# Perceiver attention on halves of TensorE's rows and columns, block attention on its diagonal blocks, and reciprocals taken before they are spread

**Trace summary.** How to read it: one execution, slowest core, us unless ns; L and a number is a source line. 1 busy time by engine, 2 the same in 40 slices (tenths; PEclk the granted TensorE clock), 3 DMA queues, 4 the chain that set the end, 5 groups by cost and what they waited for, 6 DMA issues and landing times. The chain is left out here.

```text
span 6284.9 us, 65373 instructions
## 1 busy us (share of the span) xinstructions
PE 3728.8 (59%) x19996; PEld 2506.9 (40%) x19996; DVE 3237.4 (52%) x10113; ACT 1185.0 (19%) x3247; POOL 699.3 (11%) x468
## 2 busy tenths in 40 slices
PE   4640111011005958995688685488799576868897
PEld 1210000000002537882588553276454353636675
DVE  1229999999993651113465576745300114734443
ACT  1100000000002621222100174433111010412221
POOL 0011221121210011001224000031000220000000
PEclk7875555555557878997676686588699687989999
DMA  1020110111000014441000000000000331000000
GB/s 57 31 74 16 32 32 17 31 32 32 16 17 27 3 59 175 167 167 34 7 0 7 10 3 18 1 8 6 34 0 0 113 93 20 2 12 2 2 0 28
DMA packets 233943, 218.26 MB, mean 35 GB/s; under 512 B 178928, under 2 KB 213657, under 8 KB 229210
## 3 DMA queue, kind: packets, MB, share of 16 engines
q1 hardware_dynamic: 219482, 115.67, 6.7%
q0 software_dynamic: 14208, 99.63, 4.5%
HBM read 172.26 MB, written 42.99 MB: 34 GB/s over the span
## 5 line engine op out<-in xcount | busy, mean ns | idle before, releaser
L3160 PE MATMUL psum<-L0s_read,L0s_pick 128*32 128x512 f32 x256 | 147.5, 742 | 1338.2 <-POOL L0s_read L3138 1338.2
L3160 PEld LDWEIGHTS psum<-L0s_read,L0s_pick 128*32 128x32 f32 x256 | 32.5, 133 | 1453.1 <-issue 1453.1
L3192 DVE TENSOR_TENSOR L0s_t<-L0s_hist,L0s_jin 128x64 f32<-128x64 f32 x1024 | 317.3, 310 | 90.1 <-POOL L0s_add L3129 27.9
L3193 DVE TENSOR_TENSOR L0s_t<-L0s_hist,L0s_jin 128x64 f32<-128x64 f32 x1024 | 318.6, 311 | 0.0
L2270 PE MATMUL psum<-L0f_xc,L0f_w 128*128 128x256 f32 x1344 | 299.5, 381 | 9.9 <-DMA L0f_w<-in_L_ffn_experts,L0f_experts 9.9
L3172 ACT ACTIVATE L0s_out<-psum 32x512 f32<-32x512 f32 x32 | 18.8, 587 | 1508.3 <-PE psum L3160 1508.3
L3199 DVE TENSOR_TENSOR L0s_t<-L0s_jin,L0s_ts 128x64 f32<-128x64 f32 x1024 | 296.6, 290 | 0.0
L3201 DVE TENSOR_TENSOR L0s_hist<-L0s_t 128x64 f32<-128x64 f32 x1024 | 256.6, 251 | 35.3
L2270 PEld LDWEIGHTS psum<-L0f_xc,L0f_w 128*128 128x128 f32 x1344 | 254.6, 191 | 44.3 <-issue 10.3
L3197 DVE TENSOR_TENSOR L0s_t<-L0s_t,L0s_add 128x64 f32<-128x64 f32 x1024 | 270.3, 264 | 0.0
L2312 DVE TENSOR_TENSOR L0f_inner_h<-psum,L0f_gated 128x256 f32<-128x256 f32 x168 | 71.4, 425 | 366.0 <-ACT L0f_gated L2290 365.9
(11 more groups left out here) (798 smaller groups left out, 8325.1 us busy)
## 6 DMA issues: line engine op xcount, KB each, us to landing
L2f_w<-in_L_ffn_eW POOLq DMA_DIRECT2D x16, 1024.0 KB, 8.6
L0s_jin<-L0a_rows_decay SPq DMA_DIRECT2D x64, 128.0 KB, 3.0
L0s_jin<-L0a_rows_akn SPq DMA_DIRECT2D x64, 128.0 KB, 3.2
L0s_jin<-L0a_rows_kn SPq DMA_DIRECT2D x64, 128.0 KB, 3.4
L0s_jin<-L0a_rows_v SPq DMA_DIRECT2D x64, 128.0 KB, 3.3
L0f_slot_rows<-L0f_slots_zero SPq DMA_DIRECT2D x6, 1024.0 KB, 8.7
L0f_x<-L0f_slot_rows SPq DMA_DIRECT2D x24, 256.0 KB, 9.4
L0f_out_rows<-L0f_y SPq DMA_DIRECT2D x24, 256.0 KB, 9.7
```

The lines of the kernel that those rows point to most:

```text
L3160: mm = pe.matmul(k.ps[half][:BH, :], pick[:], read[:, ts(half, HALF), c, :], start=c == 0, stop=c == KD - 1)
L3192: dve.tensor_tensor(t_a[:], prev, row(1), ALU.mult).then_inc(step, 1)
L3193: dve.tensor_tensor(t_b[:], prev, row(0), ALU.mult).then_inc(step, 1)
```

**Old kernel.**

| what | value |
|---|---|
| time, median of 3 | 6273.59 us (6272.03 to 6278.22) |
| profiled execution: time, span | 6286.64 us, 6284.9 us |
| mean granted TensorE clock | 0.752 of full speed |
| busy over the span: PE, DVE, ACT, POOL | 3728.8, 3237.4, 1185.0, 699.3 us |
| stretch 2085 to 2226 us (L0x attention): PE, DVE, ACT busy | 132.8, 117.2, 116.4 of 141 us |
| stretch 3635 to 3813 us (L1x attention): PE, DVE, ACT busy | 154.4, 148.9, 139.9 of 178 us |
| stretch 4086 to 4138 us (L2a projections): PE, DVE busy, clock | 35.2, 15.3 of 52 us, 0.73 |
| stretch 4138 to 4331 us (L2a attention): PE, DVE, ACT busy | 181.2, 99.5, 101.8 of 193 us |
| stretch 5674 to 6112 us (L3x attention, both batches with their starts) | 438 us |

**Task.**

```python
# block attention (L2a)
attn = softmax(einsum('bhnwd,bnud->bhnwu', qb, kb) * hd ** -0.5)   # qb (b, 16, n, 64, 16), kb (b, n, 64, 16)
out = einsum('bhnwu,bnud->bhnwd', attn, vb)
return out.transpose(...).reshape(B, L, 256) @ proj_w.T + proj_b

# perceiver attention (L3x): x is the context, latents are the kernel's tokens
kv = concatenate([xn @ Wkv.T, ln @ Wlkv.T], axis=1)                # 154 + 1024 keys, 4 heads of 64
qn, kn = rmsnorm(q, qn_g) * 64 ** -0.5, rmsnorm(k, kn_g)
attn = where(full_mask, einsum('bhid,bhjd->bhij', qn, kn), -finfo.max)
out = einsum('bhij,bhjd->bhid', softmax(attn), v) @ Wo.T + bo

# cross attentions (L0x, and L1x with its scores clamped)
attn = softmax(einsum('bhqd,bhkd->bhqk', q, k) / sqrt(16))         # 154 keys
```

**Modification.** The reciprocal of the cross attentions' sums is taken on 16 numbers a row and then copied out to 256. The block attention gets a kernel of its own: the scores of a tile are made only within its two windows of 64 tokens, for 32 rows (two heads) at a time, with keys laid out so that one head's channels stand beside zeros; the exponentials are taken in one instruction on differences to the maximum, and the sums come from a product with ones. The perceiver attention gets one of its own as well, for both batches in one loop: the two heads of a chunk use rows 0 to 63 and 64 to 127 of TensorE for the scores of the 1024 latents, and columns 0 to 63 and 64 to 127 for the products with the values; the 154 context keys of two heads are scored in one matmul with keys that are zero in the other half, and their last 26 rows are transposed and multiplied together for both heads.

The diff, cut to what matters (blank lines and declarations left out):

```diff
-        inv, scale = sb("inv", [P, 2, H, D]), sb("scale", [P, 2, CH, P])
+        inv, inverse, scale = sb("inv", [P, 2, H, D]), sb("inverse", [P, 2, H]), sb("scale", [P, 2, CH, P])
+        inverse_ready = sem("inverse_ready")
...
-                    dve.reciprocal(inv[:, t % 2], rowsum[:, t % 2, :].unsqueeze(2).broadcast_to([P, H, D])).then_inc(inv_ready, 1)
+                    dve.reciprocal(inverse[:, t % 2], rowsum[:, t % 2, :]).then_inc(inverse_ready, 1)
+                    dve.wait_ge(inverse_ready, t + 1)
+                    dve.tensor_copy(inv[:, t % 2], inverse[:, t % 2, :].unsqueeze(2).broadcast_to([P, H, D])).then_inc(inv_ready, 1)
...
+def block_values(k, name, weights, vd):
+            def _(pe):
+                for n in range(NBL):
+                    for c in range(CH):
+                        for e in range(2):
+                            mm = pe.matmul(k.ps[n // 16][64 * e:64 * e + 64, ts(n % 16, 32)], k.xT[:, c, ts(n, 64)], weights[:, c, e, :],
+                                           start=c == 0, stop=c == CH - 1, tile_position=(0, 64 * e), skip_group_check=True)
+                            if n % 16 == 15 and c == CH - 1:
+                                mm.then_inc(product, 1)
...
+def block_diagonal(k, name, qT, keys, vd, ones, spread):
...
+        s_all = k.psum[:, 0:4, 0:256].rearrange("p f (g n) -> p f g n", g=4)
+        o_of = lambda t: k.ps[6 + t % 2][:, 0:C]
+        r_of = lambda t: k.ps[6 + t % 2][:, C:C + P]
+        b_of = lambda t: k.ps[6 + t % 2][:, C:2 * C]
...
+            def _(pe):
+                def scores(t):
+                    if t:
+                        pe.wait_ge(lessened, t)
+                    for c in range(CH):
+                        for a in range(2):
+                            for f in range(F):
+                                rows = slice(32 * f, 32 * f + 32)
+                                mm = pe.matmul(k.ps[f][64 * a:64 * a + 64, ts(c, P)].rearrange("p (e n) -> p e n", e=2), qT[rows, c, ds(t * P + 64 * a, 64)],
+                                               keys[rows, :, ds(t * P + 64 * a, 64)], start=True, stop=True, tile_position=(32 * f, 64 * a), skip_group_check=True)
+                                if c == CH - 1:
+                                    mm.then_inc(s_ready, 1)
+                def turn(t):
+                    pe.wait_ge(p_ready, t + 1)
+                    if t:
+                        pe.wait_ge(taken, 2 * t)
+                    for x in range(8):
+                        mm = pe.transpose(k.ps[4 + x // 4][:, ts(x % 4, P)], less[:, t % 2].rearrange("p f g n -> p (f g n)")[:, ts(x, P)], k.ident[:])
+                        if x % 4 == 3:
+                            mm.then_inc(turned, 1)
+                def products(t):
+                    pe.wait_ge(taken, 2 * (t + 1))
+                    if t >= 2:
+                        pe.wait_ge(stored, t - 1)
+                    for c in range(CH):
+                        for a in range(2):
+                            for f in range(F):
+                                part = slice(32 * f, 32 * f + 32)
+                                pe.matmul(o_of(t)[part, ds(c * P + 64 * a, 64)], vd[:, 2 * t + a, :], probT[:, t % 2, 2 * f + c, ts(a, 64)],
+                                          start=c == 0 and a == 0, stop=True, tile_position=(0, 32 * f), skip_group_check=True)
+                    for c in range(CH):
+                        for f in range(F):
+                            part = slice(32 * f, 32 * f + 32)
+                            mm = pe.matmul(r_of(t)[part, :], ones[:, c, :], probT[:, t % 2, 2 * f + c, :], start=False, stop=c == CH - 1,
+                                           tile_position=(0, 32 * f), skip_group_check=True)
+                            if c == CH - 1:
+                                mm.then_inc(sums_ready, 1)
+                def spread_sums(t):
+                    pe.wait_ge(inverted, t + 1)
+                    pe.wait_ge(held, t + 1)
+                    for c in range(CH):
+                        mm = pe.matmul(b_of(t)[:, ts(c, P)], spread[:, c, :], inv[:, t % 2, :], start=True, stop=True, skip_group_check=True)
+                    mm.then_inc(spread_out, 1)
+                for t in range(TT + 3):
+                    if t < TT:
+                        scores(t)
+                    if 1 <= t <= TT:
+                        turn(t - 1)
+                    if 2 <= t <= TT + 1:
+                        products(t - 2)
+                    if t >= 3:
+                        spread_sums(t - 3)
...
+            @block.scalar
+            def _(act):
+                for t in range(TT + 2):
+                    if t < TT:
+                        act.wait_ge(lessened, t + 1)
+                        act.activation(less[:, t % 2], less[:, t % 2], ACT.Exp).then_inc(p_ready, 1)
+                    if 1 <= t <= TT:
+                        for i in range(2):
+                            act.wait_ge(turned, 2 * (t - 1) + i + 1)
+                            if t >= 3 and i == 0:
+                                act.wait_ge(sums_ready, F * (t - 2))
+                            act.copy(probT[:, (t - 1) % 2, ts(i, 4), :], k.ps[4 + i].rearrange("p (x q) -> p x q", x=4)).then_inc(taken, 1)
+                    if t >= 2:
+                        act.wait_ge(sums_ready, F * (t - 1))
+                        act.copy(qT[:, :, ts(t - 2, P)], o_of(t - 2).rearrange("p (c q) -> p c q", c=CH)).then_inc(held, 1)
+            @block.vector
+            def _(dve):
+                for t in range(TT + 4):
+                    if t < TT:
+                        dve.wait_ge(s_ready, 2 * F * (t + 1))
+                        dve.tensor_reduce(top[:, t % 2], s_all, AX.X, ALU.max).then_inc(topped, 1)
+                        dve.wait_ge(topped, t + 1)
+                        if t >= 2:
+                            dve.wait_ge(turned, 2 * (t - 1))
+                        dve.tensor_tensor(less[:, t % 2], s_all, top[:, t % 2].unsqueeze(3).broadcast_to([P, F, 4, 64]), ALU.subtract).then_inc(lessened, 1)
+                    if 3 <= t <= TT + 2:
+                        dve.wait_ge(held, t - 2)
+                        if t >= 5:
+                            dve.wait_ge(spread_out, t - 4)
+                        dve.reciprocal(inv[:, (t - 3) % 2, :], r_of(t - 3)).then_inc(inverted, 1)
+                    if t >= 4:
+                        dve.wait_ge(spread_out, t - 3)
+                        x = qT[:, :, ts(t - 4, P)]
+                        dve.tensor_tensor(x, b_of(t - 4).rearrange("p (c q) -> p c q", c=CH), x, ALU.mult).then_inc(stored, 1)
...
         out = OutWeights(k, *st.enter_context(k.sublayer("L2a_out")), w("proj_w"), w("proj_b"))
-        qT, kT, v = sb("qT", [P, CH, N]), sb("kT", [P, N]), sb("v", [P, TT * D])
-        wkv, wk8, mask = sb("wkv", [P, CH, 2 * D]), sb("wk8", [P, CH, HC, D]), sb("mask", [P, P])
-        load_all(k, "L2a_load", [(wkv[:], by_rows(w("kv_w"))), (mask[:], k.inp["c_block_mask"])])
-
-        copy_all(k, "L2a_copy", [(wk8[:, c], wkv[:, c, 0:D].unsqueeze(1).broadcast_to([P, HC, D])) for c in range(CH)])
+        qT, keys, vd = sb("qT", [P, CH, N]), sb("keys", [P, 2, N]), sb("vd", [P, N // 64, 32])
+        wkv, wk8, wv2 = sb("wkv", [P, CH, 2 * D]), sb("wk8", [P, CH, 2, HC // 2, 2, D]), sb("wv2", [P, CH, 2, 32])
+        ones, spread = sb("ones", [P, CH, 32]), sb("spread", [P, CH, P])
+        load_all(k, "L2a_load", [(wkv[:], by_rows(w("kv_w"))), (ones[:].rearrange("p c n -> p (c n)"), k.inp["c_block_rows"]),
+                                 (spread[:].rearrange("p c n -> p (c n)"), k.inp["c_sum_spread"])])
+        copy_all(k, "L2a_zero", [], [lambda e: e.memset(wk8[:], 0.0), lambda e: e.memset(wv2[:], 0.0)])
+        copy_all(k, "L2a_copy", [(wk8[:, c, e, :, e, :], wkv[:, c, 0:D].unsqueeze(1).broadcast_to([P, HC // 2, D])) for c in range(CH) for e in range(2)]
+                 + [(wv2[:, :, e, ts(e, D)], wkv[:, :, D:2 * D]) for e in range(2)])
         square_projection(k, "L2a_q", w("q_w"), k.xT, qT, scale=D ** -0.5)
-        channel_product(k, "L2a_k", lambda c, m: wk8[:, c].rearrange("p h d -> p (h d)"), lambda c, tok: k.xT[:, c, tok],
-                        lambda m, tok: kT[:, tok], m_tiles=1)
-        token_major(k, "L2a_v", lambda c, t: k.xT[:, c, ts(t, P)], lambda c: wkv[:, c, D:2 * D], D,
-                    lambda e, t, ps: e.tensor_copy(v[:, ts(t, D)], ps))
-        v_head = sb("v_head", [P, 2, H, P])
-        identb, maskb = sb16("identb", [P, P]), sb16("maskb", [P, P])
-        copy_all(k, "L2a_mask", [(identb[:], k.ident[:]), (maskb[:], mask[:])], [lambda e: e.memset(v_head[:], 0.0)])
-
-        def stage_values(pool, t, u):
-            for c in range(CH):
-                a = pool.tensor_copy(diagonal(v_head[:, u, ts(c, HC), :], 0, HC, D), v[:, ts(t, D)].unsqueeze(1).broadcast_to([P, HC, D]))
-            return a
-
```

(226 more changed lines are left out.)

63 lines of the change are left out of this document (55 added, 8 removed).

**Predicted.** TensorE was taken as the limit in each Perceiver attention, busy 182.6 of 191.0 us, and ScalarE in the first cross attention. The terms summed as 6274 - 85 - 79 - 12 = 6098 us, range 6045 to 6155.

**After the run.** Faster: a run takes 2.9% less time than it did.

The changed kernel takes 6093.55 us (median of 4, 6092.37 to 6095.17) beside 6275.91 us for the kernel before in the same comparison: a ratio of 0.9706, 95% interval 0.9689 to 0.9723, which is 174 to 195 us, in the middle 184 us (0.0294 of 6276). The profiled execution's span is 6090.6 us, at a mean granted clock of 0.748 (before: 6284.9 us, 0.752). The profiled execution of before, 6286.6 us, lay some 11 us above its median, so the two traces differ by 194 us.

A forecast was written before the change was run, and what follows sets the result against it.

The forecast's parts named there:

- -85 us for the perceiver attention: Perceiver attention: units of 10.6 us make 340 us against 384, and the starts shrink against 12 us of new filling.
- -79 us for the block attention: Block attention, 193 us before: 18 tiles at 5.9 us make 106 us, with 8 us more for keys and values.
- -12 us for the two cross attentions: Cross attentions: reciprocals of 1.74 us, 32 times, become about 0.7; ScalarE limits the first, so only 12 us arrive.
- 9 us of TensorE: Perceiver attention unit: after the change TensorE wants near 9 us, against 11.9 us a unit before.
- 2.5 us of waiting for VectorE in every second unit: Perceiver attention: VectorE waits for all exponentials before copying the first bank, about 2.5 us in every second unit.
- eight passes should halve, -2.1 us: Perceiver attention unit: the long scores, 8 instructions of 0.52 us, halve by running side by side, -2.1 us.
- hardly gain: Perceiver attention: value products hardly gain from column halves, since neighbours in a bank share one half; no size given.
- the first start: Perceiver attention: part of the first attention's start goes, unsized, against 12 us of new filling.
- the second start: Perceiver attention: the second attention's start, 28 us, goes.
- a loop of 5.9 us a tile: Block attention, diagonal blocks: scores, reduce, subtract, reciprocal and spread take 5.9 us a tile, times 18: 106 us.
- 8 us more of preparation: Block attention: keys and values cost 8 us more, beside the loop's 106 us.
- The rival: Both attentions longer, about 6,300 us: halves don't overlap, clock falls to half, single score buffer exposes exponentials; slower 0.02.

**Why the prediction was right, and where its steps were wrong.**

The time was forecast at 6098 us, 6045 to 6155, and came out at 6093.55 us. The three terms were -85 us for the perceiver attention, -79 us for the block attention and -12 us for the two cross attentions; the traces show -84.4, -73.3 and -29.5 us. That the time came out within 5 us is in part luck: the block attention gave 6 us less, the cross attentions 17 us more, and 14 of these belong to the profiled execution of the kernel before, which lay 11 us above its median. Inside the first two terms errors met as well.

**The main cause.** The kernel is faster because the two attentions that TensorE bound ask less of it, and because the perceiver attention starts once instead of twice: together 157.7 of the 187 us between the two traces. The perceiver attention fell by 84.4 us, 66.0 us of it between its first and last copies (410.2 to 344.2 us): 28.7 us are the second batch's start (from the first batch's last product at 5889.9 us to the second's first copy at 5918.6 us), which is gone since one loop serves both batches, and 37 us come off the loops, of which the halves of rows and columns are worth 10.5 us (with scores over all rows and products over all columns again, the heads' channels mixed but every wait kept, the attention took 354.7 us). The rest of the 37 us was only read from the traces, not taken apart: the context keys of two heads are scored at once, the reciprocals need fewer products, and TensorE waited for copies for 8.1 us in the 190 us of the first batch before, against 3.7 us in the 347 us of both after. Another 18.4 us lie outside of these copies: from the end of the keys' normalization to the first copy it took 31.5 us before and 11.3 us after, since the values need no laying out and the fill is shorter, and the end is 2.3 us longer. This too was only read. The block attention fell by 73.3 us, from 243.3 to 170.0 us, and putting the old one back into the changed kernel made its stretch 243.1 us again.

**The perceiver unit**, one tile of 128 tokens and one chunk of 128 channels, 32 in all. I forecast 10.6 us, as 9 us of TensorE and 2.5 us of waiting for VectorE in every second unit, which makes only 10.25 us; the rest had no source. It is 10.75 us, and both parts were wrong. TensorE needs all of it: the step "eight passes should halve, -2.1 us" is right in kind (132.0 to 74.4 us for 256 instructions), but the sum left out that each change of the array's tiling costs 0.13 to 0.15 us, 13 times a unit, which is about the 1.75 us between 9 and 10.75. VectorE's copy comes late as forecast, yet TensorE is too slow to notice; it did notice, 5.3 us in 16 waits, when products over whole columns made it quicker. I had expected the value products to "hardly gain" and they lose: with whole columns the attention took 329.4 us, 14.8 us less. The whole term is right by errors that met: the loops were to give 44 us and gave 37.3 (381.5 to 344.2 us), while the first start, whose part the sum never sized and which comes to 13 us net of the new filling, gave 18.4 us; only the second start was right, 28 us forecast and 28.7 measured.

**The block attention.** The forecast of -79 us was a loop of 5.9 us a tile, 106 us in all, with the transposes and value products left out of it, and 8 us more of preparation. Neither held, and the two errors pulled opposite ways. Preparation, from the load of the query weights to the first copy of transposed probabilities, went from 67.5 to 53.9 us, where 8 us more had been put down. A full round of the loop takes 7.6 us (4123.41 to 4199.68 us for ten tiles), and from the first maximum to the last multiplication it is 118 us, 12 more than forecast (4097.3 to 4215.5 us; the first and last rounds are shorter). One tile of it after, in order of time:

```profile
4140.89 1.23 DVE L1382 TENSOR_TENSOR L2a_a_less<-psum,L2a_a_top 128x1024 f32<-128x1024 f32 x1
4142.03 0.95 DVE L1387 RECIPROCAL L2a_a_inv<-psum 128x128 f32<-128x128 f32 x1
...
4142.90 0.36 DVE L1391 TENSOR_TENSOR L2a_qT<-psum,L2a_qT 128x256 f32<-128x256 f32 x1
...
4143.40 0.65 PE L1331 MATMUL psum<-L2a_a_probT,L2a_vd 128*32 128x64 f32 x32 [2.23 <-DVE L2a_qT L1391]
...
4143.85 0.65 PE L1336 MATMUL psum<-L2a_a_probT,L2a_ones 128*32 128x128 f32 x16
...
4144.43 1.22 PE L1345 MATMUL psum<-L2a_a_inv,L2a_spread 128*128 128x128 f32 x4
...
4145.58 1.16 PE L1309 MATMUL psum<-L2a_keys,L2a_qT 32*64 32x128 f32 x32
...
4147.02 1.22 DVE L1378 TENSOR_REDUCE L2a_a_top<-psum 128x16 f32<-128x1024 f32 x1 [3.77 <-PE psum L1309]
```

The products wait for the final multiplication of an earlier tile (L1391), which VectorE does last in its round, and the next scores stand behind them. So VectorE's 3.8 us and TensorE's 3.6 us follow one another, and each is idle while the other works. This is read from the trace and the waits in the code; no run took that wait away. The granted clock is 0.75 in this stretch, which lengthens TensorE's part as well (the same eight transposes took 1.10 us at 4154.58 us and 1.90 us at 4139.27 us); in the old block attention it was 1.00 once the loop ran.

**The cross attentions.** I gave them 12 us without having read the limit of each. The first gained nothing (137.5 to 137.1 us), but TensorE was its limit, busy for 120.7 of 123 us after the change, and not ScalarE (106.8 us) as I said. The clamped one gained 29.1 us in the traces: some 15 us at full clock, where VectorE was the fullest engine (69.6 of 72 us before), and 14 us because in the profiled execution of before the granted clock fell, to 0.66 over 16 us at the lowest, in its last tiles. With 1.24 us of other work put back on VectorE a tile went from 8.59 to 9.26 us, of the 9.57 before, so the load accounts for two thirds of the 15 us; the rest may be the wait for the late inverse and was not separated. With the short reciprocals alone in the kernel before, it took 6254.23 us against 6275.66, 16 to 33 us less.

**The rival** that both attentions come out longer, at 6,300 us, didn't come: the row halves do overlap and the perceiver attention keeps its clock at 0.99. Its lower clock came in the block attention, and there far less work outweighed it.

**What to carry to other kernels.**

Splitting TensorE's array pays where instructions that lie next to each other in the queue use different parts of it, and cost about 0.15 us at each change of tiling here; count the changes in the order of issue, not only the passes saved. Before a saving is put down, read which engine is full in that very stage and which is next: the saving ends where the next one is full. And a stage whose two engines wait for each other in turn is not bound by either; the wait that closes the ring is the thing to try to move, which no run here did.

**What the runs showed of the hardware.**

- Two 64-row matmuls of 512 columns issued next to each other overlap in full: putting them on 128 rows made the step 0.86 us longer, two passes of 0.43 us. Value passes that all use the same 64 columns started every 0.11 us, as on 128 columns: half the width without a neighbour in the other half saves nothing. Eight of them took 1.02 us up to the next transposes against 0.89 us, and the difference is the change of tiling behind them. Four context instructions on alternating halves took 0.37 us, against 0.65 us on 128 columns.
- VectorE's reciprocal took 241 ns for 16 numbers a partition and 1743 ns for 256, 6.3 ns for each further one ((1743 - 241)/240), while the copy that spreads 16 numbers to 256 took 293 ns. The 16 reciprocals of L1x before took 1741 to 1753 ns each while the granted clock went from 1.00 to 0.66, so it plays no part in them.
- In the clamped cross attention before, TensorE was busy for 61.4 of 72 us at a granted clock of 1.00, and then the clock fell, to 0.66 over 16 us at the lowest, with the same work going on; with VectorE's load put back it was 0.91 or more over 20 us, at 17.2 to 18.2 of 20 us busy. What decides between them isn't shown.
